# The order in which TensorE turns the inputs in the first stage of a four-layer kernel

### What does this kernel compute?

```python
x = x + gru(cond, x)                    # 32 steps over time, state (128, 256)
x = x + attention_block(x, cond)        # 16 heads of 128, then an MLP of 1024
x = x + second_attention(x, cond)       # 16 heads of 16
x = x + neuron_steps(cond, cond, x)     # 32 Runge-Kutta steps, coupling matrix 256x256

def cell(h, x):                         # the GRU's step
    gi, gh = x @ W_ih + b_ih, h @ W_hh + b_hh
    i_r, i_z, i_n = jnp.split(gi, 3, axis=-1)
    h_r, h_z, h_n = jnp.split(gh, 3, axis=-1)
    r, z = sigmoid(i_r + h_r), sigmoid(i_z + h_z)
    n = jnp.tanh(i_n + r * h_n)
    return (1.0 - z) * n + z * h
```

### Which lines change?

The set of cond and the rows moves from the first place to the thirteenth, in the list of sets, in TensorE's program and in VectorE's. With it move TensorE's waits for cond and the rows. The banks of the sets and the counts of the copies follow from the list.

```diff
         X_PAIRS = T // 2
-        order = ["turn"] + [f"x{i}" for i in range(X_PAIRS)] + ["coup"]
+        TURN_AT = 3 * X_PAIRS // 4
+        order = [f"x{i}" for i in range(TURN_AT)] + ["turn"] + [f"x{i}" for i in range(TURN_AT, X_PAIRS)] + ["coup"]
...
             pe.wait_ge(consts.sem, 2)
-            pe.wait_ge(cond_in.sem, 16)
-            pe.wait_ge(rows_in.sem, 16 * 12)
-            ps = set_fill(pe, "turn")
-            for c in range(C):
-                pe.transpose(ps[:, c * P:(c + 1) * P], cond[:, c * P:(c + 1) * P], ident[:, :])
-            pe.transpose(ps[:, 256:256 + N_ROWS], rows[0:N_ROWS, :], ident[0:N_ROWS, 0:N_ROWS]).then_inc(set_filled.sem, 1)
             for i in range(X_PAIRS):
+                if i == TURN_AT:
+                    pe.wait_ge(cond_in.sem, 16)
+                    pe.wait_ge(rows_in.sem, 16 * 12)
+                    ps = set_fill(pe, "turn")
+                    for c in range(C):
+                        pe.transpose(ps[:, c * P:(c + 1) * P], cond[:, c * P:(c + 1) * P], ident[:, :])
+                    pe.transpose(ps[:, 256:256 + N_ROWS], rows[0:N_ROWS, :], ident[0:N_ROWS, 0:N_ROWS]).then_inc(set_filled.sem, 1)
                 if i % 4 == 0:
                     pe.wait_ge(x_in[i // 4].sem, 16)
...
-            ps = filled_set("turn")
-            dve.wait_ge(consts.sem, 2)
-            link(dve.tensor_copy(condT[:, :, :].rearrange("p c b -> p (c b)"), ps[:, 0:C * B]))
...
             for i in range(0, X_PAIRS, 2):
+                if i == TURN_AT:
+                    ps = filled_set("turn")
+                    dve.wait_ge(consts.sem, 2)
+                    link(dve.tensor_copy(condT[:, :, :].rearrange("p c b -> p (c b)"), ps[:, 0:C * B]))
+                    dve.tensor_copy(col[:, :], ps[:, 256:256 + N_ROWS]).then_inc(set_dve.sem, 1)
+                    dve.wait_ge(set_dve.sem, set_emptied["turn"])
...
                 ps = filled_set(f"x{i}")
```

More of the change, by code:

```diff
@@ L1432, in filled_set @@
                 return set_bank[name]
-            ps = filled_set("turn")
-            dve.wait_ge(consts.sem, 2)
-            link(dve.tensor_copy(condT[:, :, :].rearrange("p c b -> p (c b)"), ps[:, 0:C * B]))
[L1438 to L1442, removed]
-            for i in range(0, X_PAIRS, 2):
+            for i in range(0, X_PAIRS, 2):
+                if i == TURN_AT:
[4 more added lines that the diff above has]
+                    dve.wait_ge(set_dve.sem, set_emptied["turn"])
+                    at_ih, at_hh = ROWS["b_ih"][0], ROWS["b_hh"][0]
+                    link(dve.tensor_tensor(bsum[:, :], col[:, at_ih:at_ih + 4], col[:, at_hh:at_hh + 4], ALU.add))
+                    link(dve.tensor_scalar(k_mask[:, :], k_mask[:, :], column("g_k"), None, ALU.mult))
                 ps = filled_set(f"x{i}")
```

### What does the profiler show before the change?

The page is one execution under the profiler, slowest core; times in us unless marked ns, Lnnn a source line. Parts: engine busy times, 40 slices in busy tenths (PEclk is TensorE's granted clock), DMA queues, the critical chain, the costliest instruction groups (busy, mean ns, idle before and its releaser), DMA issues.

```text
span 1871.2 us, 36854 instructions
## 1 busy us (share of the span) xinstructions
PE 1760.0 (94%) x15111; PEld 1469.9 (79%) x15111; DVE 1188.4 (64%) x2671; ACT 847.1 (45%) x1852; POOL 386.4 (21%) x276
## 2 busy tenths in 40 slices
PE   6999899899999999999999999999999975799998
PEld 6999788678778877877787788778778853599998
DVE  3444444475846766674677577476756656688887
ACT  2355453344345344434543544454344321377776
POOL 0156200040014004000400310040022004133333
PEclk9999999999999999999999999999999986799999
DMA  8058643243243324334242433233233200000000
GB/s 321 0 204 317 242 158 136 71 180 123 102 158 136 126 78 166 128 113 155 97 155 71 178 119 129 97 154 136 87 139 136 91 9 1 1 19 18 19 21 21
DMA packets 43615, 215.71 MB, mean 115 GB/s; under 512 B 4332, under 2 KB 12232, under 8 KB 22472
## 3 DMA queue, kind: packets, MB, share of 16 engines
q1 hardware_dynamic: 43136, 213.40, 30.5%
q10 hardware_dynamic: 328, 0.18, 0.0%
HBM read 188.01 MB, written 25.56 MB: 114 GB/s over the span
## 4 chain that ended last, share of the span: by engine, by line
PE 68%; DVE 12%; issue 9%; POOL 5%; ACT 4%; DMA 1%; ACTq 0%; POOLq 0%; SPq 0%; DVEq 0%
PE bank L846 25%; PE bank L912 14%; PE bank L895 6%; PE bank L785 4%; PE bank L775 4%; DVE arena L1565 4%; POOL arena L723 2%; PE bank L989 2%; PE bank L936 2%; PE bank L886 2%; PE bank L836 2%; PE bank L1014 2%; PE bank L1005 1%; PE bank L981 1%; PE bank L825 1%
## 5 line engine op out<-in xcount | busy, mean ns | idle before, releaser
L846 PE MATMUL bank<-xm_high,w_ring 128*128 128x512 f32 x1024 | 336.8, 400 | 8.6 <-DVE xm_low L1592 4.2
L1220 ACT ACTIVATE arena<-bank,col 128x512 f32<-128x512 f32 x256 | 173.9, 689 | 307.2 <-PE bank L846 307.2
L846 PEld LDWEIGHTS bank<-xm_high,w_ring 128*128 128x128 f32 x1024 | 193.5, 189 | 54.9 <-ACT arena L1220 5.4
L670 POOL TENSOR_TENSOR rstd<-spread,minus_half 128x4 f32<-128x4 f32 x24 | 24.3, 1013 | 947.9 <-DVE spread L1501 748.5
L846 PE MATMUL bank<-xm_low,w_ring 128*128 128x512 f32 x512 | 200.6, 392 | 0.0
L670 POOL TENSOR_TENSOR rstd<-ss,minus_half 128x32 f32<-128x32 f32 x32 | 172.8, 5430 | 111.2 <-DVE ss L1598 111.2
L912 PE MATMUL bank<-split,w_out 128*128 128x512 f32 x768 | 190.1, 398 | 0.0
L1565 DVE STREAM_TRANSPOSE arena<-arena 32x512 f32<-32x512 f32 x256 | 179.9, 703 | 5.0 <-PE bank L1005 0.2
L912 PEld LDWEIGHTS bank<-split,w_out 128*128 128x128 f32 x768 | 140.0, 188 | 36.1 <-issue 7.3
L846 PE MATMUL bank<-w_ring,xm_high 128*128 128x512 f32 x512 | 161.4, 396 | 0.0
L1220 ACT ACTIVATE arena<-bank 128x512 f32<-128x512 f32 x176 | 103.7, 594 | 124.7 <-PE bank L846 78.1
(11 more groups left out here) (157 smaller groups left out, 3202.5 us busy)
## 6 DMA issues: line engine op xcount, KB each, us to landing
w_ring<-w_parts SPq DMA_DIRECT2D x128, 1024.0 KB, 6.0
w_out<-w_parts SPq DMA_DIRECT2D x32, 1024.0 KB, 4.6
w_parts<-split SPq DMA_DIRECT2D x40, 512.0 KB, 3.4
arena<-in_L_cond_qkv_w SPq DMA_DIRECT2D x12, 512.0 KB, 9.5
arena<-in_x SPq DMA_DIRECT2D x4, 1024.0 KB, 9.4
out_x<-arena SPq DMA_DIRECT2D x32, 128.0 KB, 1.7
arena<-in_L_cond_out_w SPq DMA_DIRECT2D x1, 2048.0 KB, 9.9
arena<-in_L_cond_ffn_w SPq DMA_DIRECT2D x4, 512.0 KB, 7.3
```

The lines of the kernel that those rows point to most:

```text
L670: pool.tensor_tensor(dst, src, minus_half[:, 0:n], ALU.pow).then_inc(dst_ready.sem, 1)
L846: last = mm(ps[:, :], narrow(c, n), wide(c, w), start=((c, n, w) == (0, 0, 0)), stop=((c, n, w) == last_pass))
L1220: act.activation(dst, ps[:, 0:width], func, **kw).then_inc(ring.emptied_sem["act"], 1)
```

### How fast was the old version?

| what | value |
|---|---|
| median of 3 runs | 1873.62 us (1871.53 to 1874.71) |
| the profiled execution | 1872.94 us, span 1871.2 us |
| TensorE matmul busy | 1760.0 us (94%) |
| VectorE, ScalarE, GpSimd busy | 1188.4, 847.1, 386.4 us |
| mean granted TensorE clock | 0.979 |
| DMA read, written | 188.01 MB, 25.56 MB |

### Did it help?

Run time stayed within half a per cent, down by 0.25%.

| kernel | median us | lowest to highest | runs |
|---|---|---|---|
| before, all runs of this comparison | 1871.07 | 1869.59 to 1874.71 | 8 |
| changed | 1867.20 | 1865.22 to 1868.52 | 8 |

The ratio is 0.9975, with a 95% interval of 0.9965 to 0.9985: 4.7 us of 1871.07 (2.8 to 6.5 us). The ratio weighs all runs of both kernels; the two medians alone lie 3.9 us apart, the means 4.6 us. In the profiled executions the span falls from 1871.2 to 1866.4 us; that execution's own time was 1868.17 us.

A forecast was written before the change was run, and what follows sets the result against it. The opening was taken as bound by loads and order, not work; starting the recurrence at 19.4 to 19.9 instead of 26.1 us gains 6.2 to 6.7 us, nearly whole at the end: 1867.4 us, between 1865.0 and 1870.5.

The forecast's parts named there:

- The opening is bound by the landing of the last bias row: Opening: TensorE stands idle until the last bias row lands at 14.5 us; loads and order bind it, not work.
- The pieces of x land early enough to turn twelve pairs ahead of the rows: Opening: x's four pieces land between about 6.7 and 14.8 us, so twelve of sixteen pairs fit under the bias-row wait.
- 23 transposes are left, and with the last copy they end at 17.8 to 19.7 us: Behind 14.8 us: 3 + 16 + 4 transposes take 2.3 to 4.2 us, then a 0.70 us copy.
- The GRU's own weights become the last wait, and it starts at 19.4 to 19.9 us: GRU start: its weights, issued at 4.3 us, land at 19.3 us; start at about 19.4 to 19.9 us.
- The GRU's start before, 26.1 us: Kernel before: the last copy of the opening ends at 26.0 us and the recurrence starts behind it, at 26.1 us.
- The forecast of 6.2 us: GRU start: lower end of the 6.2 to 6.7 us predicted to be gained by the earlier start.
- The strongest way to no gain: Recurrence: slow rate costs some 2.5 us, start at 20.2 us; about 3.4 us remain, 1870.2 us; within 0.2% given 0.17.
- The gain reaches the end nearly whole: Behind the opening: everything hangs on one chain of TensorE's work, so nearly all of 6.2 to 6.7 us should arrive.
- The time, 1867.4 us: Whole kernel: predicted time, between 1865.0 and 1870.5 us, with chance 0.80 for faster by over 0.2%.

### Why was the prediction right, and where a term was off?

The main cause of the measured 4.7 us (ratio 0.9975, interval 0.9965 to 0.9985; 0.9967 when it was run again) is that TensorE turns twelve of the sixteen pairs of x while the bias rows are still on their way, so that the GRU starts at 18.6 to 18.7 us instead of 24.9 to 26.1 us. It is shown by the kernel that kept the new order and put only TensorE's two waits, for cond and the rows, back at the head of its program: it took 1871.48 us beside 1871.77 us for the kernel before, ratio 0.9999. Point by point:

- *The opening is bound by the landing of the last bias row.* Right. In two traces of before the rows landed at 14.54 and 13.71 us and every transpose stood behind them.
- *The pieces of x land early enough to turn twelve pairs ahead of the rows.* Right, but only just: those 48 transposes ran from 6.33 to 13.45 us in one traced execution, with 0.62 us of waiting behind them, and from 6.47 to 14.68 us in another, with none.
- *23 transposes are left, and with the last copy they end at 17.8 to 19.7 us.* Right in kind, at its fast end or 0.1 us ahead of it: they ran from 14.06 to 16.74 us, the copy until 17.69 us; in the other execution from 14.51 to 17.17 us, the copy until 18.12 us.
- *The GRU's own weights become the last wait, and it starts at 19.4 to 19.9 us.* The wait is the right one, in the chain and in the waits. The term was 0.7 to 1.3 us too late: the matrix landed at 18.60 and 18.69 us, not at 19.3, and the start was 18.64 and 18.73 us in two traces.
- *The GRU's start before, 26.1 us.* This term was mis-sized by about as much. It was read from one execution, and a late one: in a second one of the same kernel the GRU started at 24.90 us, 0.83 us of the difference by the rows' landing and 0.41 us by faster transposes (9.13 against 9.54 us for the sixteen pairs); with the waits put back it started at 24.82 us. By these traces the lead is nearer 6.2 than 7.5 us. The two errors, a start after that was put 0.7 to 1.3 us too late and a start before that was read up to 1.2 us too late, all but cancel. That is not wholly luck: both come from the same execution, in which the rows landed at 14.54 instead of 13.71 us and the GRU's weights at 19.3 instead of 18.7 us. The forecast of 6.2 us lies inside the intervals of both comparisons.
- *The strongest way to no gain: the slow rate comes back for the GRU's first step and costs 2.5 us.* It did in one execution and cost 1.65 us there (4.57 against 2.92 us for the first 24 matmuls; granted clock 0.62 and 0.53). In a second execution of the same kernel those matmuls took 2.94 us. The idle times before were 1.90 us in the slow case, and 1.56 us in the fast one; with eight pairs ahead of the rows instead of twelve, transposes were fast behind 1.67 us too. A kernel with the gap filled by 18 transposes of no use was fast in its first step (2.94 us), and no faster in all (0.9975). Idle time as the cause fits these traces, but rests on a single slow case; it is not shown. That loads running beside it slow it down is ruled out, since the DMA engines were as busy beside the fast passes (share 1.01) as beside the slow one.
- *The gain reaches the end nearly whole.* On average about so (4.7 and 6.2 us measured, against a lead of about 6.2 us), but not in each execution. The attention layers take the batch in eight lots of 16. This table gives the starts of five marks and the span, in us, from the traces of six executions; the first mark is the GRU's second group of 24 matmuls, and "TensorE kept busy" is the kernel before with 84 transposes of no use ahead of its wait for the rows:

| execution | GRU, 2nd group | first lot's projections | residual sum of lot 1 | of lot 8 | Runge-Kutta | span |
|---|---|---|---|---|---|---|
| before | 29.05 | 214.63 | 335.10 | 1519.78 | 1620.82 | 1871.2 |
| changed | 23.21 | 208.67 | 330.17 | 1514.92 | 1615.08 | 1866.4 |
| before, 2nd trace | 27.82 | 214.09 | 335.57 | 1518.44 | 1619.55 | 1869.8 |
| changed, 2nd trace | 21.67 | 207.17 | 327.46 | 1512.29 | 1613.27 | 1863.6 |
| waits put back | 27.74 | 213.32 | 334.93 | 1520.60 | 1620.09 | 1871.6 |
| before, TensorE kept busy | 25.05 | 210.24 | 330.87 | 1518.30 | 1618.46 | 1869.7 |

Between the first two rows the lead is 5.8 us at the second group, 6.0 at the first lot, 4.9 after it and after the eighth, 5.7 at the Runge-Kutta steps and 4.8 at the end; between the next two it is 6.2, 6.9, 8.1, 6.2, 6.3 and 6.2 us. The work between two marks is the same in all six; its length is not. From the start of the first lot's projections to lot 1's sum it is 120.3 to 121.6 us, and from there to lot 8's it is 1182.9 to 1187.4 us. Part of this is where the clock rises behind an idle stretch. Here is TensorE at the first lot, before (first fence) and in the second trace of before (second fence), after the same idle time:

```profile
214.63 0.80 PE L846 MATMUL bank<-xm_high,w_ring 128*128 128x512 f32 x1 [4.18 <-DVE xm_low L1592]
...
218.18 0.63 PE L846 MATMUL bank<-xm_high,w_ring 128*128 128x512 f32 x2
```

```profile
214.09 0.80 PE L846 MATMUL bank<-xm_high,w_ring 128*128 128x512 f32 x1 [4.18 <-DVE xm_low L1592]
...
218.95 1.06 PE L846 MATMUL bank<-xm_high,w_ring 128*128 128x512 f32 x2
...
220.08 0.63 PE L846 MATMUL bank<-xm_high,w_ring 128*128 128x512 f32 x2
```

A pair takes 1.06 us at the slow rate and 0.63 us at the fast one. One execution is fast 3.6 us after the start, the other only 6.0 us after; the granted clock from 218 to 220 us is 0.96 in the first and 0.53 in the second. From the first mark of the lot to its sum the first takes 120.5 us and the second 121.5 us. The part of the spread that lies among the lots is left open. The kernel with TensorE kept busy shows it from the other side. Against the second trace of before it was 2.8 us ahead at the second group of the GRU and 0.1 us at the end, and its timed ratio was 0.9996 (0.9987 to 1.0006), a gain of 0.7 us (-1.1 to 2.4). So a lead at the GRU's start is not yet a gain at the end, and why so little of this one arrived stays open.

- *The time, 1867.4 us.* Measured: 1867.20 us. That the two agree to 0.2 us is partly luck: the forecast started from 1873.62 us, the median of three runs, and the kernel before had a median of 1871.07 us over eight. The gain of 4.7 us is the fairer measure of the forecast's 6.2 us.

### What carries over to other kernels?

An engine that works in program order should begin with what lands first: list the landings of all its inputs, put the wait for each just ahead of its first use, and see which landing is last in the new order, because that one sets the size of the gain. Take the time of a load from more than one trace; here one start of the GRU in the same kernel lay 1.2 us from the other, a quarter of the whole effect. A gain of some us at the head of a long kernel is best found from marks inside the trace, as the stages behind it vary by as much between executions (1182.9 to 1187.4 us from lot 1 to lot 8); whether it arrives is told by repeated timed runs alone: of a lead of 2.8 us at the GRU, 0.7 us were measured.

### What did the runs show of the hardware?

- A row of 0.5 KB, issued at 5.9 to 6.3 us, landed 7.3 to 8.2 us later (13.21, 13.45, 13.71 and 14.54 us in four traces), while loads issued on another engine's queue from 0.8 us on, 4 MB of x first, kept the DMA engines busy (share 1.0). The Trainium skill, page "DMA: Bandwidth & Descriptors", section "Issuing engines are not separate DMA queues", says that loads from different issuing engines run on the same 16 DMA engines and interleave; these landings agree.
- The granted clock column shows 1.00 over the whole opening of before, also where TensorE does 11 transposes in 2 us (17 to 19 us) rather than 20 (21 to 23 us). The rate of equal instructions told what the column did not.
- After the same idle time of 4.18 us, TensorE came back to the fast rate after 3.6 us in one execution of the same kernel and after 6.0 us in another.
